# A fused attention and recurrence kernel: q, k and v products two chunks ahead, and masking in two pieces

**Trace summary.** How to read it: one execution, slowest core, us unless ns; L and a number is a source line. 1 busy time by engine, 2 the same in 40 slices (tenths; PEclk the granted TensorE clock), 3 DMA queues, 4 the chain that set the end, 5 groups by cost and what they waited for, 6 DMA issues and landing times.

```text
span 449.9 us, 13153 instructions
## 1 busy us (share of the span) xinstructions
PE 382.3 (85%) x4294; PEld 297.6 (66%) x4294; DVE 315.6 (70%) x1556; ACT 245.5 (55%) x1209; POOL 210.8 (47%) x594
## 2 busy tenths in 40 slices
PE   4679887778999979899889999999999999888762
PEld 4456666555434558778778778878778788676541
DVE  4677577635215657777888888888888888785684
ACT  2644344322456554556766766766667666553463
POOL 3488988986102463263362452553542642633000
PEclk9999999967999985555555555555555555555555
DMA  7511111111000000000000000000000000000000
GB/s 184 137 20 28 25 25 19 26 19 20 1 1 1 1 1 1 2 2 3 1 2 2 1 12 4 1 3 12 0 0 12 0 0 13 2 3 12 2 12 24
DMA packets 25350, 7.16 MB, mean 16 GB/s; under 512 B 19432, under 2 KB 24624, under 8 KB 25296
## 3 DMA queue, kind: packets, MB, share of 16 engines
q1 hardware_dynamic: 23536, 6.15, 6.3%
q10 hardware_dynamic: 1760, 0.34, 0.4%
HBM read 4.38 MB, written 2.10 MB: 14 GB/s over the span
## 4 chain that ended last, share of the span: by engine, by line
PE 51%; DVE 26%; ACT 8%; issue 7%; POOL 5%; DMA 2%; ACTq 0%; DVEq 0%; POOLq 0%
PE psum L715 9%; PE psum L695 6%; POOL kbd L344 4%; PE psum L686 4%; PE psum L705 4%; PE psum L629 3%; DVE rh_hi L1481 3%; PE psum L551 2%; PE psum L618 2%; ACT g_r L1018 2%; DVE hg_hi L1527 2%; DVE hg_lo L1531 2%; DVE rh_lo L1485 2%; PE psum L696 2%; PE psum L723 2%
## 5 line engine op out<-in xcount | busy, mean ns | idle before, releaser
L407 POOL TENSOR_TENSOR fac_a<-root,inv_a 128x64 f32<-128x64 f32 x16 | 5.1, 319 | 138.7 <-DVE inv_a L1407 138.7
L1018 ACT ACTIVATE g_r<-psum 128x16 f32<-128x16 f32 x128 | 23.5, 184 | 56.9 <-PE psum L696 56.6
L692 PE MATMUL psum<-hg_hi,w_lo 128*128 128x16 f16 x254 | 47.5, 192 | 7.5 <-DVE hg_hi L1527 6.6
L344 POOL TENSOR_TENSOR kbd<-kv,kmask 128x256 f32<-128x256 f32 x64 | 42.4, 693 | 23.3 <-ACT kv L916 12.6
L1044 ACT ACTIVATE add<-psum 128x16 f32<-128x16 f32 x128 | 23.8, 186 | 42.6 <-PE psum L696 39.9
L692 PEld LDWEIGHTS psum<-hg_hi,w_lo 128*128 128x128 f16 x254 | 33.0, 130 | 20.3 <-DVE hg_hi L1527 18.8
L695 PE MATMUL psum<-hg_lo,w_lo 128*128 128x16 f16 x254 | 38.3, 184 | 7.5 <-DVE hg_lo L1531 1.8
L693 PE MATMUL psum<-hg_hi,w_hi 128*128 128x16 f16 x254 | 43.2, 175 | 0.0
L1481 DVE TENSOR_TENSOR rh_hi<-g_r,hg 128x16 f16<-128x16 f32 x127 | 22.8, 180 | 28.8 <-ACT g_r L1018 26.8
L1027 ACT ACTIVATE h_rnn<-psum,b_rnn 128x16 f32<-128x16 f32 x128 | 35.6, 278 | 11.6 <-PE psum L696 11.3
L1527 DVE TENSOR_TENSOR_SCAN hg_hi<-keep,add 128x32 f16<-128x32 f32 x128 | 29.0, 227 | 15.2 <-ACT add L1044 10.8
(11 more groups left out here) (228 smaller groups left out, 1356.1 us busy)
## 6 DMA issues: line engine op xcount, KB each, us to landing
v_dram<-kv SPq DMA_DIRECT2D x15, 64.0 KB, 2.2
v_c<-v_dram SPq DMA_DIRECT2D x15, 64.0 KB, 1.8
out_t<-x_all SPq DMA_DIRECT2D x7, 128.0 KB, 1.9
x_all<-in_x SPq DMA_DIRECT2D x3, 256.0 KB, 5.3
w_ff<-in_w_ff SPq DMA_DIRECT2D x1, 512.0 KB, 8.1
w_rec<-in_w_rec SPq DMA_DIRECT2D x1, 256.0 KB, 6.3
w_qkv<-in_w_qkv SPq DMA_DIRECT2D x1, 192.0 KB, 2.7
x_all<-in_x SPq DMA_DIRECT2D x1, 192.0 KB, 3.7
```

What stands on the lines that cost most here:

```text
L344: pool.tensor_tensor(kbd[:, par, at, :, :], bc(kv[:, par, 0, :].rearrange("p (o s) -> p o s", o=CT)[:, at, :], 2, 8), bc(bc(kmask[:, :], 1 ...
L692: pe.matmul(ps, w_lo[:, w, :], hi, start=False, stop=False, skip_group_check=True)
```

**Starting point.**

| | before |
|---|---|
| median of 3 runs | 452.1 us (450.6 to 454.08) |
| the profiled execution's own time | 451.65 us |
| its span in the profile | 449.9 us |
| TensorE busy (matmul) | 382.3 us, 85% |
| VectorE busy | 315.6 us, 70% |
| ScalarE busy | 245.5 us, 55% |
| GpSimd busy | 210.8 us, 47% |
| mean granted TensorE clock | 0.669 of full speed |

**Reference program.**

```python
# layer 1: weights of x by a softmax over the 16 sequences, then attention among them
w = softmax(einsum('bd,bsd->bs', cond, x) / sqrt(128), axis=0)
q, k, v = split(einsum('sbe,fe->sbf', x * w, in_proj))        # 16 heads of 8
x = x + out_proj(softmax(q @ k.T * 8**-0.5) @ v)              # s, t: the 16 sequences; b: the step
# layer 2: linear maps, a feed-forward with quantized weights plus low-rank terms
x = x + ffn(cond2(cond, x))
# layer 3: a tanh recurrence over the steps, then a complex linear recurrence,
#          which needs the inverse of a 64 x 64 complex matrix V
x = x + lru(rnn(x, cond), V, inv(V))
# layer 4: a gated recurrence over the steps, then a per-channel network
x = x + net(gru(x, cond))
```

**Modification.**

`PARTS` goes from 4 to 2, so GpSimd masks k and v of a chunk in two operations of 128x512 each where it had four of 128x256. The products `qkv` of chunk c + 2 now stand at the end of chunk c, behind the second Newton product (those of chunk 1 stay in chunk 0), and ScalarE's copies of them move likewise, behind the Newton copy. TensorE's wait for `kbd` and `q_par` comes after the transposes of the probabilities. From the chunk on in which the Newton iteration has ended (c = 12), the output product `attn_o(c - 2)` stands ahead of the moved products' old place, right after the scores.

```diff
-PARTS = 4
+PARTS = 2
 ...
                 n, odd, b = NEWTON_FIRST + NEWTON_PER_CHUNK * c, 1 - par, c - 1
-                if front:
-                    pe.wait_ge(s_kbd, PARTS * (c + 1))
-                    pe.wait_ge(s_qpar, 2 * c + 2)
                 if back:
                     pe.wait_ge(s_exp, c)
                     for h in range(2):
                         mm = pe.transpose(bank[5][:, 128 * h:128 * h + 128], probs[:, 8 * h:8 * h + 8, :], ident[:, :])
                     mm.then_inc(s_pt, 1)
                 if front:
+                    pe.wait_ge(s_kbd, PARTS * (c + 1))
+                    pe.wait_ge(s_qpar, 2 * c + 2)
 ...
                     mm.then_inc(s_sc, 1)
-                if c >= 2 and not front:
+                if c >= 2 and n >= NEWTONS:
                     attn_o(c - 2)
                 newton_x(n - 1)
-                if ahead:
-                    qkv(c + 1, odd)
+                if c == 0:
+                    qkv(1, 1)
 ...
                 if front:
                     newton_t(n)
-                    if c >= 2:
+                    if c >= 2 and n < NEWTONS:
                         attn_o(c - 2)
                     newton_x(n)
 ...
                 if front:
                     newton_t(n + 1)
+                if ahead2:
+                    qkv(c + 2, par)
 ...
# ScalarE
-                if ahead:
-                    kv_parts(c + 1, odd)
-                    q_parts(c + 1, odd)
+                if c == 0:
+                    kv_parts(1, 1)
+                    q_parts(1, 1)
                 if front:
                     newton_ev(n)
+                if ahead2:
+                    kv_parts(c + 2, par)
+                    q_parts(c + 2, par)
```

**Effect.** The edit saved 3.0% of the run time.

| | before | after |
|---|---|---|
| median of 5 runs (lowest to highest) | 452.1 us (450.6 to 454.08) | 438.87 us (438.7 to 446.07) |
| ratio to before, 95% interval | | 0.9699 (0.9661 to 0.9737) |
| span of the profiled execution | 449.9 us | 438.3 us |
| TensorE busy in it | 382.3 us | 376.6 us |
| GpSimd busy in it | 210.8 us | 199.7 us |

The account below looks back on a forecast made before the run. The prediction took GpSimd's masking, in a loop with the wait for k's copy, to come close to setting the attention chunks' pace. Savings of 5.6 + 1.5 + 1, about 8 us, gave 444 us, range 438 to 450.5.

Parts of the forecast that it names:

- The mechanism it named: Attention chunks: moving the products to the end of the chunk two ahead readies k about a whole masking earlier.
- The term for the full-clock chunks: Attention between 20 and 118 us, outside the last two chunks: GpSimd's idle time ahead of k, 5.6 us counted as saved.
- The term for the last chunks: Last two attention chunks: of 5.0 us GpSimd idle, about 1.5 us saved, since TensorE at half clock binds itself.
- The rival: Attention before 94 us: denser TensorE falls to 0.50 clock earlier, ending about 457 us; slower by over 1% given 0.09.
- The pieces: GpSimd's masking of k and v: halved count nearly free of effect, 1 us counted over some 30 maskings.
- the rest simply starts sooner: After the attention: the later recurrent part just begins earlier, with no gain or loss of its own counted.

**Why the prediction was right in its range and wrong about where.**

**The main cause.** The kernel became faster, 438.87 us against 452.1 us, mostly because chunks 12 to 15 of the attention take 12.68 us instead of 22.06 us. These 9.4 us have two parts. About 4.0 us are TensorE's clock: in the kernel before TensorE idled and then ran from 94 us on at half clock for about 13 us; with that idle time filled by useless products, and nothing else changed, the same stretch took 18.07 us, at full clock. The other 5.4 us are the order of the loop and the pieces: at full clock in both, GpSimd is 7.7 us of the chain that ended last in that stretch of the filled kernel, and isn't in that of the changed one; about 0.8 us is work that now stands ahead of the stretch. Undoing single parts of the change costs, at full clock, 3.8 us (four pieces again, with the one long wait filled), 1.7 us (the last three chunks' products back) and 1.0 us (the output product back); these overlap, since their sum is more than 5.4 us. Over the whole kernel the move is what counts: with four pieces and everything else of the change the kernel took 441.41 us (0.9744 of before), while two pieces alone in the old order gave 1.005.

**The direction and the total.** The forecast was 444 us, from a gain of about 8 us, with a range of 438 to 450.5 us. It was right in sign and range, and the gain was 13.2 us. The mechanism it named, that k masked earlier frees the loop, is there: TensorE's waits for `kbd`, 4.7 us before, are gone. That k waited for its copy was read rightly too: ScalarE's copy ran from 65.05 to 65.33 us, and the masking began at 65.45 us. That the total lay in the range, 0.87 us above its lower end, is in part luck: one term was too large, and the one for the last chunks was a sixth of what came.

**The term for the full-clock chunks.** 5.6 us were counted, all of GpSimd's idle time ahead of k outside the last two chunks. Measured from chunk 3 to 12: 3.5 us. GpSimd's idle time did not vanish but went from 10.6 to 8.1 us in the whole stretch, because TensorE, VectorE and ScalarE set the pace next: of the 51.65 us TensorE is 33.1 us of the chain that ended last, VectorE 7.8 us, ScalarE 6.5 us and GpSimd nothing, where GpSimd had been 12.7 us of 55.17 us. An engine's idle time is not the gain of removing its cause.

**The term for the last chunks.** 1.5 us were counted, because TensorE "has only half its clock and binds itself". This step failed, and it was the big one: 9.4 us. The half clock was taken as given for that stretch of time, while it was a result of the schedule that the change removed. Nor did TensorE bind itself there: in the window of the kernel before that the prediction cited, 94 to 96 us, it was busy 1.43 of 2 us and GpSimd 1.92.

**The rival had the sign wrong.** The prediction's strongest counter-case was that TensorE, packed more densely, would fall to half clock earlier. In the attention chunks the traces show the opposite order: in the kernel before TensorE was busy 2.53 of 4 us ahead of the fall; with two pieces alone 0.34 of 2 us; with the move and four pieces 0.70 of 2 us. Where useless products filled the idle time, in the old order and in the new, the clock stayed at 1.00. In the changed kernel it was busy 3.95 of 4 us, twice in a row, and kept 1.00. The Trainium skill, page "TensorE: Matmul & The Clock Gate", section "What's actually happening", says of the gate that "the default state is throttled, and activity releases the throttle". In the attention chunks the traces agree with it. Two things remain unexplained. Not every gap brings a fall: the kernel before kept 1.00 past 86 to 88 us, where TensorE was busy 0.78 of 2 us. And in the recurrences of the kernel before the clock stays at 0.50 from about 166 us on, though from 180 to 380 us TensorE is busy 36.2 to 37.6 of every 40 us; no run tests what keeps it there.

**The pieces.** Two wide pieces were costed at 2.3 us and 1 us in all. They take 2.06 us undisturbed, so a masking is 0.3 us shorter. Yet two pieces alone in the old order gave 1.005 of the time of before: a two-column operation of VectorE took 1.04 us instead of 0.17 us behind a wide piece, TensorE then waited 2.66 us, and from chunk 3 to 12 the kernel took 57.48 us instead of 55.17 us (some 1.5 us of such a loss also came in the old order with four pieces, when the clock fell in the same chunk). With the moved products the same pieces cost 0.9 us from chunk 3 to 12 (51.65 against 50.79 us) and save 3.8 us from 12 to 15 at full clock, where GpSimd otherwise sets the pace. In the totals, 438.87 us with two pieces against 441.41 us with four, the intervals of the ratios overlap. So the halved count gains nothing without the move; with it the stretches say some 3 us (3.8 less 0.9), which the totals don't confirm clearly. The Trainium skill, page "SBUF — State Buffer", sections "Who interferes with whom" and "Summary: rules for kernel authors", says that a VectorE instruction with two SBUF inputs contends with a GpSimd instruction that reads SBUF, and that the second to issue blocks until the first is done. The 1.04 us, which ended with the masking at 70.12 us, agree with it.

**What came after.** It was assumed that the rest simply starts sooner. VectorE's last operation of the first feed-forward tile began 13.30 us earlier (108.15 against 121.45 us), that of the second only 11.64 us (123.01 against 134.65 us), and the span ended 11.6 us earlier. So 1.7 us were given back between the two tiles, where the clock was at 0.50 around 112 to 115 us. It fell after 1.06 us of work from 108 to 110 us and 1.30 us from 110 to 112 us. This is not a lasting cost of the change: in six of the eight profiled executions, the kernel before among them, 13.20 or 13.21 us lie between these two operations, against 14.86 us here, and two of the six had the same 1.06 and 1.30 us of work there and kept 1.00. The profiled execution took 440.1 us, the median 438.87 us, so the usual run may well be without this fall; that is not shown.

**What stays open.** How the 5.4 us divide among the parts of the change can't be said, as the parts overlap. One part, TensorE's wait for `kbd` behind the transposes of the probabilities, was never undone by itself. Some executions also fall to half clock early, before chunk 3, and why the same gap brings a fall in one execution and not in another is open; what starts the early ones was not tried.

**What to carry to other kernels.**

A stretch at half clock in the profile of before isn't a property of that stretch: look at what TensorE did just ahead of it, and ask whether the change fills or opens idle time there. TensorE's waits on another engine can be filled with independent products. Moving real ones into them gained twice here, by the wait and by the clock. Wider operations on GpSimd saved about 0.15 us each, but a small operation of VectorE waited up to 1 us behind them, so time them together with what runs beside them.

**What was not expected of the hardware.**

- 19 useless products, put into TensorE's waits, made the kernel faster: ratio 0.992 (0.9879 to 0.9961), with chunks 12 to 15 at 18.07 us instead of 22.06 us.
- A VectorE operation on two columns took 1.04 and 1.02 us beside a 128x512 masking on GpSimd, and 0.17 and 0.25 us in the kernels with 128x256 pieces.
- Two 128x512 operations took 2.06 us where four of 128x256 took 2.35 us, about 0.15 us for each operation saved.
- The same gap in TensorE's work (1.06 us in one window of 2 us and 1.30 us in the next) was followed by a fall to half clock in one profiled execution and by none in two others.
